# Turning the third piece's first layer by DMA, with new orders on all engines

## What was changed

Piece 2's first layer is no longer turned by TensorE and copied by ScalarE, but by four transposing DMAs that SyncE issues, as piece 3's already was; the product that reads it waits for those DMAs. The order of work is changed on TensorE (the transposes leave it, one fold and one projection change places), SyncE, GpSimd, ScalarE and VectorE. The diff, cut to its core:

```diff
--- before.py
+++ after.py
@@ -39,15 +39,15 @@
         ("t", 0, 0), ("t", 0, 1), ("m", 0, 0, 0), ("m", 0, 0, 1), ("t", 1, 0), ("m", 0, 1, 0),
         ("t", 1, 1), ("m", 0, 1, 1), ("m", 1, 0, 0), ("m", 1, 0, 1), ("m", 1, 1, 0),
         ("m", 1, 1, 1), ("f1", 0, 0), ("f1", 0, 1), ("f1", 0, 2), ("f1", 0, 3), ("f1", 1, 0),
-        ("f1", 1, 1), ("f1", 1, 2), ("t", 2, 0), ("t", 2, 1), ("f1", 1, 3), ("m", 2, 0, 0),
-        ("m", 2, 0, 1), ("m", 2, 1, 0), ("m", 2, 1, 1), ("f2", 0), ("f2", 1), ("f2", 2),
-        ("f2", 3), ("f2", 4), ("m", 3, 0, 0), ("m", 3, 0, 1), ("m", 3, 1, 0), ("m", 3, 1, 1),
-        ("p", 0, 0), ("p", 0, 1), ("p", 0, 2), ("p", 0, 3), ("f2", 5), ("p", 1, 0),
-        ("p", 1, 1), ("f2", 6), ("f2", 7), ("p", 1, 2), ("p", 1, 3), ("f", 0, 0), ("f", 0, 1),
-        ("p", 2, 0), ("f", 0, 2), ("f", 0, 3), ("p", 2, 1), ("p", 2, 2), ("f", 1, 0),
-        ("f", 1, 1), ("p", 2, 3), ("f", 1, 2), ("f", 1, 3), ("f", 2, 0), ("f", 2, 1),
-        ("p", 3, 0), ("p", 3, 1), ("p", 3, 2), ("p", 3, 3), ("f", 2, 2), ("f", 2, 3),
-        ("f", 3, 0), ("f", 3, 1), ("f", 3, 2), ("f", 3, 3),
+        ("f1", 1, 1), ("f1", 1, 2), ("f1", 1, 3), ("m", 2, 0, 0), ("m", 2, 0, 1),
+        ("m", 2, 1, 0), ("m", 2, 1, 1), ("f2", 0), ("f2", 1), ("f2", 2), ("f2", 3), ("f2", 4),
+        ("m", 3, 0, 0), ("m", 3, 0, 1), ("m", 3, 1, 0), ("m", 3, 1, 1), ("p", 0, 0),
+        ("f2", 5), ("p", 0, 1), ("p", 0, 2), ("p", 0, 3), ("p", 1, 0), ("p", 1, 1), ("f2", 6),
+        ("f2", 7), ("p", 1, 2), ("p", 1, 3), ("f", 0, 0), ("f", 0, 1), ("p", 2, 0),
+        ("f", 0, 2), ("f", 0, 3), ("p", 2, 1), ("p", 2, 2), ("f", 1, 0), ("f", 1, 1),
+        ("p", 2, 3), ("f", 1, 2), ("f", 1, 3), ("f", 2, 0), ("f", 2, 1), ("p", 3, 0),
+        ("p", 3, 1), ("p", 3, 2), ("p", 3, 3), ("f", 2, 2), ("f", 2, 3), ("f", 3, 0),
+        ("f", 3, 1), ("f", 3, 2), ("f", 3, 3),
     ]
     return order
 
@@ -267,9 +267,9 @@
             def turn_wp(i):
                 e.wait_ge(wp_scaled, i + 1)
                 if i == 0:
-                    e.wait_ge(turned, 12)
+                    e.wait_ge(turned, 8)
                     for jt in range(4):
-                        e.wait_ge(turned1[jt], 16)
+                        e.wait_ge(turned1[jt], 32)
                 e.dma_start_transpose(out=wpb[:, :, 128 * i:128 * (i + 1)],
                                       in_=scaled(i)).then_inc(wp_turned, 16)
 
@@ -306,15 +306,19 @@
             load_first(0, 1)
             load_first(0, 2)
             load_first(0, 3)
+            turn1(2, 0)
+            turn1(2, 1)
+            turn1(2, 2)
+            turn1(2, 3)
             pack_bias()
             load_wp()
             turn1(3, 0)
             turn1(3, 1)
             turn1(3, 2)
             turn1(3, 3)
-            load_second(0)
             turn_wp(0)
             turn_wp(1)
+            load_second(0)
             turn_wp(2)
             turn_wp(3)
             turn_wp(4)
@@ -322,34 +326,34 @@
             turn_wp(6)
             turn_wp(7)
             load_second(1)
+            turn(0, 0)
             load_second(2)
-            turn(0, 0)
             turn(0, 1)
             turn(0, 2)
             turn(0, 3)
             turn(1, 0)
-            store(0, 0)
             turn(1, 1)
             turn(1, 2)
             turn(1, 3)
             turn(2, 0)
+            store(0, 0)
             turn(2, 1)
-            turn(2, 2)
             store(0, 1)
             store(0, 2)
+            turn(2, 2)
             store(0, 3)
-            turn(2, 3)
             store(1, 0)
             store(1, 1)
+            store(1, 2)
+            turn(2, 3)
+            store(1, 3)
             turn(3, 0)
             turn(3, 1)
-            store(1, 2)
-            store(1, 3)
             store(2, 0)
             store(2, 1)
+            store(2, 2)
             turn(3, 2)
             turn(3, 3)
-            store(2, 2)
             store(2, 3)
             store(3, 0)
             store(3, 1)
@@ -418,16 +422,16 @@
 
 
             load_ws(0)
+            load_first(1, 0)
             rstd0(0)
-            load_first(1, 0)
+            rstd0(1)
+            rstd0(2)
             load_ws(1)
-            rstd0(1)
             load_first(1, 1)
             load_ws(2)
             load_ws(3)
-            rstd0(2)
+            load_w2(0)
             rstd0(3)
-            load_w2(0)
             load_first(2)
             load_w1(0)
             load_w2(1)
@@ -477,10 +481,7 @@
                 out = pair("t", q, jt // 2)[:, 512 * (jt % 2):512 * (jt % 2 + 1)].bitcast(BF16)
                 if n == 0:
                     e.wait_ge(id_in, 16)
-                if q < 2:
-                    e.wait_ge(xn01_ready[q][jt], 1)
-                else:
-                    e.wait_ge(xn_ready, n - 7)
+                e.wait_ge(xn01_ready[q][jt], 1)
                 for g in range(8):
                     mm = e.transpose(out[:, 128 * g:128 * (g + 1)],
                                      xn1[:, jt, 128 * g:128 * (g + 1)], ident[:, :])
@@ -491,9 +492,9 @@
                 job = 2 * h + ep
                 if q == 0:
                     e.wait_ge(ws_in[job], 16)
-                if job == 0 and q >= 3:
+                if job == 0 and q >= 2:
                     for jt in range(4):
-                        e.wait_ge(turned1[jt], 16 * (q - 2))
+                        e.wait_ge(turned1[jt], 16 * (q - 1))
                 elif job == 0:
                     wait_read(e, "t", q, 0)
                     wait_read(e, "t", q, 1)
@@ -618,10 +619,6 @@
             fold1(1, 0)
             fold1(1, 1)
             fold1(1, 2)
-            turn(2, 0)
-            turn(2, 1)
-            turn(2, 2)
-            turn(2, 3)
             fold1(1, 3)
             scan_in(2, 0, 0)
             scan_in(2, 0, 1)
...
@@ -712,8 +709,8 @@
                     e.wait_ge(shift0_ready, n + 1)
                 else:
                     e.wait_ge(ln_ready, n - 5)
-                if q > 3:
-                    e.wait_ge(turned1[jt], 16 * (q - 3))
+                if q > 2:
+                    e.wait_ge(turned1[jt], 16 * (q - 2))
                 elif q >= 1:
                     e.wait_ge(turned, n - 3)
                 e.activation(xn1[:, jt, :], xs[:, SLOT1[q], jt, :], AF.Identity,
@@ -842,8 +839,8 @@
             e.wait_ge(g_step, 2)
             e.activation(sx[:, 0:1], one[:, :], AF.Ln)
             shift0(0)
+            apply1(0, 0)
             shift0(1)
-            apply1(0, 0)
             apply1(0, 1)
             turned_out(0, 0)
             turned_out(0, 1)
@@ -851,9 +848,9 @@
             turned_out(0, 3)
             rstd(1, 0, 2)
             m_out(0, 0, 0)
+            turned_out(1, 0)
+            rstd(1, 2, 4)
             m_out(0, 0, 1)
-            rstd(1, 2, 4)
-            turned_out(1, 0)
             apply1(1, 2)
             turned_out(1, 1)
             inverse(0, 0)
@@ -865,116 +862,112 @@
             inverse(0, 1)
             stats_act(2, 0)
             stats_act(2, 1)
-            m_out(1, 0, 1)
             stats_act(2, 2)
             stats_act(2, 3)
+            m_out(1, 0, 1)
             m_out(1, 1, 0)
+            m_out(1, 1, 1)
             rstd(2, 0, 4)
+            inverse(1, 0)
+            apply1(2, 0)
+            apply1(2, 1)
             fold1_out(0, 0)
-            m_out(1, 1, 1)
+            apply1(2, 2)
+            apply1(2, 3)
             fold1_out(0, 1)
             fold1_out(0, 2)
-            apply1(2, 0)
-            apply1(2, 1)
-            apply1(2, 2)
             fold1_out(0, 3)
             inverse(1, 1)
-            apply1(2, 3)
-            inverse(1, 0)
             fold1_out(1, 0)
             fold1_out(1, 1)
-            fold1_out(1, 2)
-            turned_out(2, 0)
-            turned_out(2, 1)
-            turned_out(2, 2)
-            turned_out(2, 3)
-            cast(0)
-            fold1_out(1, 3)
             stats_act(3, 0)
             stats_act(3, 1)
             stats_act(3, 2)
+            fold1_out(1, 2)
+            fold1_out(1, 3)
+            stats_act(3, 3)
             m_out(2, 0, 0)
             m_out(2, 0, 1)
-            stats_act(3, 3)
             m_out(2, 1, 0)
+            cast(0)
             m_out(2, 1, 1)
             rstd(3, 0, 4)
             inverse(2, 0)
             apply1(3, 0)
             apply1(3, 1)
+            fold2_out(0)
             apply1(3, 2)
             apply1(3, 3)
-            fold2_out(0)
+            scale_wp(0)
+            inverse(2, 1)
+            scale_wp(1)
             fold2_out(1)
-            inverse(2, 1)
-            scale_wp(0)
-            scale_wp(1)
+            fold2_out(2)
+            fold2_out(3)
+            fold2_out(4)
             scale_wp(2)
             scale_wp(3)
-            fold2_out(2)
             scale_wp(4)
             scale_wp(5)
-            fold2_out(3)
-            fold2_out(4)
             scale_wp(6)
+            scale_wp(7)
             m_out(3, 0, 0)
+            cast(1)
             m_out(3, 0, 1)
```

(132 more changed lines are left out.)

## What the kernel has to compute

```python
def _layernorm(x, axis=-1, eps=1e-5): ...            # (x - mean) / sqrt(var + eps)

def _L0_attn_ref(x, W_m, v_vec, W_proj, out_scale):   # x: [8, 2048, 1024]
    ...
    residual = x
    xn = rms_norm(x)
    M = (xn @ W_m.T).reshape(B, T, k, 2, 2)           # k = 256
    norms = jnp.sqrt(jnp.sum(jnp.square(M), axis=(-2, -1), keepdims=True))
    M = M / jnp.maximum(norms, 1e-06)
    S = parallel_prefix_matmul(M)                     # S[t] = M[t] @ ... @ M[0]
    h = jnp.matmul(S, v_vec[None, None]).squeeze(-1)
    h = h.reshape(B, T, k * 2)
    out = h @ W_proj.T
    return residual + out_scale[None, None, :] * out

def _L0_ffn_ref(x, weight, aux_weight1, aux_weight2, bias):
    h = jnp.einsum('btc,cd->btd', x, weight)
    h = jnp.einsum('btc,cd->btd', h, aux_weight1)
    h = jnp.einsum('btc,cd->btd', h, aux_weight2)
    return jnp.tanh(h + bias)

x = x + _L0_attn_ref(_layernorm(x, axis=-1), L0_attn_W_m, L0_attn_v_vec, L0_attn_W_proj, L0_attn_out_scale)
x = x + _L0_ffn_ref(_layernorm(x, axis=-1), L0_ffn_weight, L0_ffn_aux_weight1, L0_ffn_aux_weight2, L0_ffn_bias)
```

## Where the time went without the edit

| | before |
|---|---|
| time, median of 3 runs | 231.55 us (231.51 to 231.88) |
| the profiled execution | 231.42 us |
| its span on the slowest core | 229.6 us |
| TensorE busy | 214.7 us (94%) |
| VectorE busy | 187.9 us (82%) |
| ScalarE busy | 169.4 us (74%) |
| GpSimd busy | 43.5 us (19%) |
| transposes on TensorE (L485) | 96, 241 ns each |
| copies of turned tiles on ScalarE (L739) | 12, 1023 ns each |

### One profiled run, no edit

The page is one execution under the profiler, slowest core; times in us unless marked ns, Lnnn a source line. Parts: engine busy times, 40 slices in busy tenths (PEclk is TensorE's granted clock), DMA queues, the critical chain, the costliest instruction groups (busy, mean ns, idle before and its releaser), DMA issues.

```text
span 229.6 us, 3861 instructions; the slowest of 8 cores (227.2 to 229.6 us)
## 1 busy us (share of the span) xinstructions
PE 214.7 (94%) x1170; PEld 104.6 (46%) x1170; DVE 187.9 (82%) x295; ACT 169.4 (74%) x237; POOL 43.5 (19%) x79
## 2 busy tenths in 40 slices
PE   7638999999999999999999699999999999999993
PEld 7637644444444644444443344443444444444441
DVE  0677758899789999799999898999999889993624
ACT  2074499999889899979997369897957493599532
POOL 1476000000001000000000041542596110033000
PEclk9976999999999999999999999999999999999999
DMA  4999999999976999007799499443059956639994
GB/s 123 261 233 248 211 202 320 171 165 174 220 244 108 246 228 161 4 0 135 129 309 140 151 300 312 85 74 68 0 137 155 292 105 228 209 119 242 305 360 188
DMA packets 33076, 42.25 MB, mean 184 GB/s; under 512 B 27040, under 2 KB 27040, under 8 KB 31776
## 3 DMA queue, kind: packets, MB, share of 16 engines
q1 hardware_dynamic: 29984, 25.19, 42.0%
q0 software_dynamic: 2736, 16.78, 33.9%
q10 hardware_dynamic: 336, 0.04, 0.1%
HBM read 35.69 MB, written 8.39 MB: 192 GB/s over the span
## 4 chain that ended last, share of the span: by engine, by line
PE 48%; DVE 18%; issue 12%; ACT 7%; DMA 6%; SPq 6%; DVEq 1%; POOL 1%; ACTq 0%; POOLq 0%
PE ps L587 23%; PE ps L560 12%; SPq L273 5%; DMA xs<-x 5%; PE ps L502 5%; PE ps L545 5%; DVE tmp L1138 4%; ACT xn L719 2%; PE ps L516 2%; DVE tmp L1188 2%; DVE ab L1158 2%; DVE tmp L1095 2%; PE ps L576 1%; DVE ab L1069 1%; DVE P L1110 1%
## 5 line engine op out<-in xcount | busy, mean ns | idle before, releaser
L587 PE MATMUL ps<-w,xnT 128*128 128x512 bf16 x256 | 56.6, 379 | 0.0
L502 PE MATMUL ps<-xnT,ws 128*128 128x512 bf16 x240 | 52.6, 379 | 0.0
L587 PEld LDWEIGHTS ps<-w,xnT 128*128 128x128 bf16 x256 | 24.4, 98 | 30.1 <-issue 1.8
L502 PEld LDWEIGHTS ps<-xnT,ws 128*128 128x128 bf16 x240 | 23.3, 98 | 27.9 <-issue 0.6
L560 PE MATMUL ps<-wpb,hT 128*128 128x512 bf16 x128 | 28.8, 379 | 2.9 <-DMA wpb<-wstage 2.4
L530 PE MATMUL ps<-w,w 128*128 128x512 bf16 x128 | 28.1, 379 | 0.2 <-ACT sq L755 0.2
L545 PE MATMUL ps<-w,w 128*128 128x512 bf16 x128 | 28.2, 379 | 0.0
L826 ACT ACTIVATE bt<-ps 128x1024 f32<-128x1024 f32 x15 | 15.2, 1018 | 10.1 <-PE ps L587 8.8
L560 PEld LDWEIGHTS ps<-wpb,hT 128*128 128x128 bf16 x128 | 12.3, 97 | 18.5 <-issue 3.8
L410 POOL TENSOR_SCALAR nm<-xsum 128x1 f32<-128x1 f32 x16 | 7.7, 481 | 69.0 <-DVE xs L1245 51.9
L751 ACT ACTIVATE ab<-ps 128x1024 f32<-128x1024 f32 x16 | 16.4, 1023 | 5.0 <-PE ps L502 3.6
(11 more groups left out here) (101 smaller groups left out, 329.4 us busy)
## 6 DMA issues: line engine op xcount, KB each, us to landing
w<-w_ffn POOLq DMA_DIRECT2D x8, 512.0 KB, 16.7
xs<-x POOLq DMA_DIRECT2D x2, 2048.0 KB, 29.7
xs<-x SPq DMA_DIRECT2D x2, 2048.0 KB, 10.8
y<-xs SPq DMA_DIRECT2D x8, 512.0 KB, 3.3
xs<-x SPq DMA_DIRECT2D x4, 512.0 KB, 8.3
ws<-w_scan POOLq DMA_DIRECT2D x4, 512.0 KB, 13.9
xs<-x POOLq DMA_DIRECT2D x2, 1024.0 KB, 11.6
w<-w_ffn1t POOLq DMA_DIRECT2D x2, 1024.0 KB, 35.0
```

The costliest lines, as they stand in the source:

```text
L502: mm = e.matmul(pair("m", q, h, ep)[:, 512 * e2:512 * (e2 + 1)], ws[:, job, e2, g, :], xnT[:, q % 2, g, :], start=(g == 0), stop=(g == 7))
L587: mm = e.matmul(pair("f", q, jt)[:, sl], xnT[:, q % 2, g, 128 * jt:128 * (jt + 1)], w123[:, g, sl], start=False, stop=(g == 7))
```

## Expected

It took TensorE as nearly gapless from 20 to 225 us, with VectorE's fourth scan capping the gain; earlier projection, less possible PSUM and start delays, summed to about 1.0 us less, 230.6 us (8 in 10 for 228.6 to 233.0).

## Timing with the edit

Change in run time: +1.4%.

| | before | after |
|---|---|---|
| time, median | 231.72 us of 4 runs | 236.0 us of 4 runs (234.8 to 241.01) |
| ratio after to before | | 1.0144, 95% interval 1.0093 to 1.0195 |
| the profiled execution | 231.42 us | 241.01 us |
| its spans, eight cores | 227.2 to 229.6 us | 230.4 to 239.2 us |
| TensorE busy, slowest core | 214.7 us | 213.5 us |

The change made the kernel slower by 1.4%.

A forecast was written before the change was run, and what follows sets the result against it.

The forecast's parts named there:

- TensorE and ScalarE are relieved of 1.95 and 3.77 us: Third piece: 32 transposing matmuls leave TensorE (1.95 us), four copies leave ScalarE (3.77 us); TensorE's part alone worth nothing.
- The turned projection weights come 2 to 3 us earlier, and the projection starts near 126 us: Fourth piece's normalisation to projection: freed ScalarE and earlier VectorE statistics bring the start from 128.09 to near 126 us.
- PSUM waits: First fold, around 54 to 68 us: ScalarE's later copies may make TensorE wait 1 to 3 us for a free buffer.
- VectorE finishes the fourth scan at 195.11 us, and unless its chain moves forward the end can gain at most about 1 us: Fourth scan ends 1.56 us before its projection; that less half a microsecond for ScalarE's casts caps the gain.
- The way to the other side: First two scans on VectorE delayed some 2 us, all reaching the end: 233 us; slower by over 0.2%: 0.30.
- The transposing DMAs cost SyncE 5.53 us and land behind ScalarE one by one: Third piece's four added DMAs on SyncE, read from the fourth piece's: 5.53 us of queue, behind ScalarE's normalisation, one tile each.

## Review

### Why the prediction was wrong

The forecast was 230.6 us, faster; measured was 236.0 us, slower by 1.4%.

**The main cause is that VectorE's chain of scans, from which the change takes nothing, got longer through the new orders: it starts 1.1 us later, and from its first matrix scaling to the end of the fourth scan it takes 1.7 us more (161.6 us against 159.9 us).** These are medians of the profiled executions, for the kernel after over the four cores that did not have to wait for one of the third piece's transposing DMAs; about 0.6 us come back behind the scan, and these cores end 2.4 us later than before (230.9 us against 228.5 us). VectorE has no gap over 0.9 us in that stretch, so it is held by its own list and the short waits in it.

Runs with parts of the change show both halves. The new orders at the start alone, put into the kernel before, cost 0.75% (interval 0.37 to 1.13) and moved the first scaling from 34.4 to 35.8 us. Those behind the projection alone cost 1.12% (0.63 to 1.61) and made the stretch from the projection to the fourth scan's end 3.1 us longer; in the whole change that stretch is 1.3 to 1.5 us longer. In both runs the third piece was turned by TensorE as before. The two together are 1.9%, and the whole change measured 1.44% (0.93 to 1.95). They do not simply add up, since the second part costs less in the company of the rest.

Step by step:

- *TensorE and ScalarE are relieved of 1.95 and 3.77 us.* So it came: TensorE's transposes and ScalarE's four copies are gone. But what TensorE was spared it lost again in the same stretch, in waits of 1.31 and 1.18 us for PSUM pairs. The forecast had named 1 to 3 us for them; it should have set them against the gain, which they cancel.
- *The turned projection weights come 2 to 3 us earlier, and the projection starts near 126 us.* **This step failed.** On core 0, where the forecast had read 128.09 us, it started at 128.18 us, and on the median of the eight cores at 130.1 us against 126.9 us. The path was taken for ScalarE's, from the fourth piece's normalisation on. On core 0 of the kernel after that normalisation starts at 102.36 us, against 102.41 us, and ScalarE sat idle for 2.67 us ahead of it, waiting for VectorE's shift: time freed on ScalarE did not move it, as VectorE's chain released it. And TensorE itself now came late to the projection, through the start, the PSUM waits and 1.40 us for a weight. Two readings behind this step were loose: ScalarE is busy in 7 to 9 tenths of every slice only up to about 126 us, later down to 3 tenths; and the last transposing DMA of the weights starts at 125.30 us, 1.2 us before the end of the 13.32 us of issuing, so that the two may not be added.
- *VectorE finishes the fourth scan at 195.11 us, and unless its chain moves forward the end can gain at most about 1 us.* **This step failed too, and it made the sign wrong.** The binding engine was right; that its chain could move back was left out of the sum. It moved to 196.59 us on core 0, to 197.0 us in the median of the four cores without a late transpose and to 198.8 us in that of all eight (before: 194.0 us). From the projection to there VectorE is busy for the same time, 62.7 us on core 0 of the kernel after and 62.6 us on core 1 of the kernel before, but idle for 5.7 us and not 4.4 us. In these 5.7 us 0.88 us belong to one moved addition: it waits 0.42 us for a tanh at its new place ahead of the fourth scan, and where it had stood, between a sum and the product that reads it, VectorE now waits 0.46 us. The forecast read the new list of VectorE for what it holds and not for what each entry waits for and keeps apart.
- *The way to the other side: scans delayed by 2 us at the start, 233 us.* The cause was right for its part, and the size was 1.1 us. The last reciprocal root of the first piece, now behind five DMA issues of GpSimd, starts TensorE's fourth transpose 1.5 us later. With only GpSimd's order changed in the kernel before the loss was 0.6% (0.30 to 0.89). What this way lacked is the second half, behind the projection.
- *The transposing DMAs cost SyncE 5.53 us and land behind ScalarE one by one.* That was read from the fourth piece's, which landed within 3.6 us. The third piece's are issued beside 512 KB weight loads. With the turning alone put into the kernel before, they took up to 27.4 us to land, TensorE waited for them for 20.8 us on one core, and the kernel took 249.83 us, 6.9% more. With the new orders, which issue them about 3 us earlier, four cores of the profiled execution were spared and four waited 1.5 to 8.6 us. When the loads were held until the transposes had landed, no landing took over 5.9 us, yet the time stayed 1.5% (0.7 to 2.3) above the kernel before. So this was missed altogether, and it would have been fatal in the old orders. Its share of the 1.4% is not known: the held loads made the second fold wait 1.2 to 3.1 us on five cores, which may hide what the transposes gave back.

The Trainium skill, "DMA: Bandwidth & Descriptors", section "Queues, rings and completion order", says that each DMA engine takes turns between the queues that have work, a packet at a time. The late landings fit this, but no run here shows the turns themselves. Four more transposes are 31264 - 27040 = 4224 more packets under 512 B, 1056 for each tile; one landed in 3 us away from the weight loads of the other queue and in 18.1 us beside them. "Advanced Engine Details and Errata", section "X-Bar Transpose (TRN2)", of the Trainium skill says that transposing DMAs are as fast as ordinary ones on this chip. The trace does not bear this out in full: on core 6 of the kernel after a transposing DMA of 256 KB took at least 3.1 us to land and the two plain stores of 256 KB at the kernel's end 2.4 us (median), though these go to another memory.

What stays open: the new orders in the middle, between the start and the projection, have no run of their own. Nor was there a run with the turning by DMA, the transposes kept clear of the loads at no cost, and neither of the two costly ends. In the three executions that were not profiled the median core took about 231.8 us, where the four cores without a late transpose had 230.9 us and the kernel before 228.5 us. That late landing makes the remaining 0.9 us is likely but not shown, and what it adds on the slowest core is open.

### What to carry to other kernels

Before work is taken off one engine, look which engine's chain releases the work behind it: here VectorE did at both places, and 2 us of TensorE and 4 us of ScalarE were worth nothing. When a list of work is reordered, ask of each moved entry what it waits for at its new place, what stands behind it, and what it kept apart at its old one: one addition moved ahead of the binding scan cost 0.42 us of waiting in front and left a gap of 0.46 us behind. Price a transposing DMA in the stretch where it will run, by the DMA share there, and not by its twin in a quiet one.

### What the runs showed of the hardware

A transposing DMA of a 128 x 1024 bf16 tile, 1056 small packets, landed in 3.0 to 3.6 us away from the weight loads, and took up to 27.4 us beside loads of 512 KB from GpSimd's queue. In the kernel after, where one took 18.1 us, the DMA share then was 1.28 to 1.30 at only 52 to 137 GB/s. SyncE's queue is held as well: issuing one took 1.2 to 1.3 us as a rule, and up to 16.8 us there. Whether a core is hit differs from core to core in one execution (228.7 and 243.3 us with the old start put back, with equal programs), so such a collision first shows as a spread of the cores.
